# Eight transformer layers in one kernel: halved value products, loads before the barrier, divisions and statistics moved

## The diff under test

Eight edits. (1) The value product of a step whose columns begin in the first half, and that has no second one beside it, is issued in two halves of columns: one after the first two score products, one after the next two; the weights that place the row-maxima products become 4, 0, 4 instead of 2, 2, 4. (2) The pieces of units 0 to 3 are loaded inside the prepare stage, behind blocks 3 and 5; the wait for the stores moves from that stage's end to the core's queue. The loop over blocks is unrolled. (3) In a0, a1 and b1 six of the eight blocks are divided by VectorE within the core from two steps ahead of the last unit on, one every second step; tiles are laid out so that each operation covers four units. (4) The output bias is added to x by GpSimd in the core. (5) `bn_stats` of a block is taken right behind the addition that completes it, in the finish stage, in the experts' stage and, for the first layer, behind the loads of x, which come in four parts. (6) The finish stage has no loops, and the latent core no stand-in entries. (7) The latent core loads unit u+2 only where it wasn't loaded early. (8) The turn of a block in the experts' stage covers two more pairs.

```diff
+EARLY = {3: (0, 1), 5: (2, 3)}
+FIRST_UNITS = sum(EARLY.values(), ())
+DIVIDED = 6
...
-    parts = [... for part, cost in enumerate((2, 2, 4))]
+    parts = [... for part, cost in enumerate((4, 0, 4))]
...
# prepare stage, SyncE
+            for n in range(NB):
...
+                if n in EARLY:
+                    for half in range(2):
+                        sp.wait_ge(stored[half], store_done)
...
+                    for u in EARLY[n]:
+                        (load_latent_unit if latent else load_unit)(sp, A, scratch, u, loaded)
-            for p in range(2):
-                sp.wait_ge(stored[p], store_done * (NB // 2 + 1))
...
# core, SyncE
-            load(0)
-            load(1)
             move_maxima(0)
+            for half in range(2):
+                sp.wait_ge(stored[half], 16 * 6 * (NB // 2))
...
+                if u + 2 < UNITS and u + 2 not in FIRST_UNITS:
+                    sp.wait_ge(pv_done, NS * (u - 1))
+                    load_unit(sp, A, scratch, u + 2, loaded)
...
# core, GpSimd
+                    if s == TB and L["bias_out"] is not None and G <= u < G + NB:
+                        x = X[:, (u - G) * TB:(u - G + 1) * TB, :]
+                        nc.gpsimd.tensor_tensor(x, x, L["bias_out"][:, :].unsqueeze(1).broadcast_to([P, TB, P]), ALU.add).then_inc(x_biased, 1)
...
# core, TensorE
+                lo, hi = q0 if first else BW // 2, BW if second else BW // 2
                 for j in range(HG):
-                    mm = pe.matmul(acc[VW * j:VW * (j + 1), q0:BW], A["V"][u % 2][:, kt, j, :],
-                                   prob[:, s % RING_P, j, q0:BW], start=kt == 0, stop=last)
-                mm.then_inc(pv_done, 1)
+                    mm = pe.matmul(acc[VW * j:VW * (j + 1), lo:hi], A["V"][u % 2][:, kt, j, :],
+                                   prob[:, s % RING_P, j, lo:hi], start=kt == 0, stop=last and second)
+                if second:
+                    mm.then_inc(pv_done, 1)
...
+            def in_halves(s):
+                return len(values[s]) == 1 and steps[values[s][0] % NS][2] < BW // 2
...
                             if part == 0 and len(values[s]) > 1:
                                 value_at(u, values[s][0], general)
+                            elif part == 0 and in_halves(s):
+                                value_at(u, values[s][0], general, second=False)
                         elif values[s]:
-                            value_at(u, values[s][-1], general)
+                            value_at(u, values[s][-1], general, first=not in_halves(s))
...
# core, VectorE
+                    n, at_once = divmod(NS * u + s - DIVIDE_FROM, 2)
+                    if at_once == 0 and 0 <= n < DIVIDED:
+                        dve.wait_ge(st_read, st_no["output", 2 * (n // 2 * G + G) - 1] + 1)
+                        divider.divide(nc, dve, n, 0)
...
# finish stage, VectorE
+            for n in range(done, min(done + TB, NB)):
+                divider.divide(nc, dve, n, done)
+            for n in range(NB):
+                add(n)
+                if done + TB <= n + TB < NB:
+                    divider.divide(nc, dve, n + TB, done)
+                if n > 0:
+                    stats(n - 1)
+            stats(NB - 1)
...
# experts, VectorE
+            def take_stats(n):
+                dve.wait_ge(x_added, n + 2)
+                for t in range(TB):
+                    at = ds((n - 1) * TB + t, 1)
+                    nc.vector.bn_stats(C["stats"][:, at, :].rearrange("p a e -> p (a e)"), X[:, at, :].rearrange("p a e -> p (a e)"))
...
+                if k == LAG + 4 and not first(n):
+                    take_stats(n)
```

More of the change, by code:

```diff
@@ L136, in beside_of @@
 def beside_of(steps, rows):
-    parts = [(s, part, (BW - q0) * cost) for s, (_, _, q0, _) in enumerate(steps) for part, cost in enumerate((2, 2, 4))]
+    parts = [(s, part, (BW - q0) * cost) for s, (_, _, q0, _) in enumerate(steps) for part, cost in enumerate((4, 0, 4))]
     beside = [[[] for _ in range(3)] for _ in steps]
@@ L159, in beside_of, with load_unit, load_latent_unit @@
     return beside, early, parts[split_at][0]
+def load_unit(sp, A, scratch, u, loaded):
+    q = u % RING_Q
+    for h in range(2):
+        for first, count in ((0, 3), (3, 2), (5, 1)):
+            r0 = HALF * h + D * first
+            sp.dma_start(A["K"][q][r0:r0 + D * count, :, :],
+                         scratch["k"][u, h, 0:count, :, :, :].rearrange("c d r n -> (c d) r n")).then_inc(loaded[q], 16)
+        for t in range(NTERM):
+            r0 = HALF * h + D * t
+            sp.dma_start(A["Q"][q][r0:r0 + D, :, :], scratch["q"][u, h, Q_TERMS[t], :, :, :]).then_inc(loaded[q], 16)
+def load_latent_unit(sp, A, scratch, u, loaded):
+    q = u % RING_Q
+    for t in range(NTERM):
+        for name, dst, piece in (("ql", A["Q"], Q_TERMS[t]), ("kl", A["K"], K_TERMS[t])):
+            sp.dma_start(dst[q][D * t:D * (t + 1), :, :],
+                         scratch[name][u, :, piece, :].rearrange("(j d) n -> d j n", d=D)).then_inc(loaded[q], 16)
+        r0 = R_ROW + 4 * t
+        sp.dma_start(A["Q"][q][r0:r0 + 4, :, :],
+                     scratch["qr"][u, :, Q_TERMS[t], :].rearrange("(j d) n -> d j n", d=4)).then_inc(loaded[q], 16)
+        one = scratch["kr"][u // G, :, K_TERMS[t], :]
+        sp.dma_start(A["K"][q][r0:r0 + 4, :, :], one.unsqueeze(1).broadcast_to([4, HG, S])).then_inc(loaded[q], 16)
 def over_blocks(eng, first, ahead, rest_of):
@@ L182, in layernorm_all @@
 def layernorm_all(nc, X, C, dve, act_sem, sd_sem, chain, T):
[L184 to L187, removed]
+    _, mean, sd, rstd, t1, t2 = T
+    stats = C["stats"]
     chain.link(nc.vector.tensor_tensor(t1[:, :], stats[:, :, 1], stats[:, :, 4], ALU.add))
@@ L206, in attention_prepare @@
         psum = lambda name, dt=F32: ctx.enter_context(nc.psum_tensor(nm + name, [P, BW], dt))
[L208 removed]
+        T = [None] + [sb(n, [P, NT]) for n in ("mean", "sd", "rstd", "t1", "t2")]
         _, mean, sd, rstd, t1, _ = T
@@ L226, in attention_prepare @@
         turned = {n: sb("turned" + n, [r, BW]) for n, r in parts if n in roped}
-        pieces = {n: sb("pieces" + n, [r, 2, 3, BW], BF16) for n, r in parts}
+        pieces = A["pieces"]
         if suffix:
@@ L272, in _ @@
                         sp.dma_start(A["K"][b][at:at + MAX_ROWS, :, :], ones[:, :, :]).then_inc(ones_stored, 16)
[L273 to L286, removed]
@@ L287, in _ @@
-            for p in range(2):
-                sp.wait_ge(stored[p], store_done * (NB // 2 + 1))
+            for n in range(NB):
+                i, p = n // 2, n % 2
+                if not latent:
+                    for name in "qk":
+                        sp.wait_ge(third_ready[name], n + 2)
+                        for c in range(3):
+                            sp.dma_start(
+                                scratch[name][i * G:(i + 1) * G, :, c, :, :, p * BW:(p + 1) * BW].rearrange("u h d r n -> (u h) (d r) n"),
+                                pieces[name][:, p, c, :]).then_inc(stored[p], 16)
+                for dst, name, first, rows, entries in stores:
+                    sp.wait_ge(third_ready[name], n + 2)
+                    sp.dma_start(
+                        scratch[dst][i * entries:(i + 1) * entries, :, :, p * BW:(p + 1) * BW].rearrange("u r c n -> (u r) c n"),
+                        pieces[name][first:first + rows, p]).then_inc(stored[p], 16)
+                if n in EARLY:
+                    for half in range(2):
+                        sp.wait_ge(stored[half], store_done)
+                    if latent:
+                        sp.wait_ge(pads_ready, 2)
+                        sp.wait_ge(zeros_ready, RING_Q)
+                    for u in EARLY[n]:
+                        (load_latent_unit if latent else load_unit)(sp, A, scratch, u, loaded)
@@ L654, in attention_core @@
             low_ready, low_stored, floors_loaded = sem("low_ready"), sem("low_stored"), sem("floors_loaded")
-        loaded = [sem(f"loaded{b}") for b in range(RING_Q)]
+        loaded, stored = A["loaded"], A["stored"]
         v_loaded = sem("v_loaded")
@@ L690, in _ @@
         def _(sp):
[L691 to L700, removed]
             def move_maxima(v):
@@ L830, in output_of, with through_v @@
                 mm.then_inc(st_full, 1)
-            def through_v(u, s, general):
+            def through_v(u, s, general, first=True, second=True):
                 qb, kt, q0, diagonal = steps[s]
@@ L1047, in _ @@
         def _(sp):
[L1048 to L1066, removed]
-            def body(u, q, i):
[L1070 to L1075, removed]
+            for half in range(2):
+                sp.wait_ge(stored[half], 16 * 4 * (NB // 2))
+            def body(u, q, i):
+                if u + 2 < UNITS and u + 2 not in FIRST_UNITS:
+                    sp.wait_ge(pv_done, RING_P + NS * (u - 1))
+                    load_latent_unit(sp, A, scratch, u + 2, loaded)
             over_units(sp, body)
```

(123 more changed lines are left out.)

123 lines of the change are left out of this document (38 added, 85 removed).

## What the kernel has to compute

```python
x = x + attn_a0(layernorm(x));  x = x + moe0(layernorm(x))
x = x + attn_b0(layernorm(x));  x = x + moe0(layernorm(x))
x = x + attn_a1(layernorm(x));  x = x + moe1(layernorm(x))
x = x + attn_b1(layernorm(x));  x = x + moe1(layernorm(x))
# x: 4 x 1024 x 128 f32; 16 heads of 8 dimensions
# a0: causal, with biases.      b0: causal, latent q and kv, rotary part, scores clipped.
# a1: causal, scores clipped; p = e / (sum(e) + 1e-6) + 1e-8, divided by its sum again.
# b1: not causal, rotary, output bias.
# moe0: 15 relu experts of 128 (top 3) and a shared one; moe1: 8 gelu experts of 512
#       (highest 2*tokens of all scores) and a shared one; every expert computed for every token.
```

## Where the time went without the edit

| | |
|---|---|
| time, median of 3 runs | 4502.54 us (4492.24 to 4507.74) |
| the profiled execution: its time, its span | 4479.87 us, 4478.1 us |
| mean granted TensorE clock | 0.899 of full speed |
| busy: PE, DVE, ACT, POOL | 80%, 60%, 63%, 34% of the span |
| a0: last output copied by ScalarE, first division, first addition, first statistic of the next stage | 643.7, 645.4, 660.8, 674.5 us |
| a1: first division, first addition | 2415.2, 2468.3 us |
| exponentials of a0 and a1 (1536), idle before them | 645.6 us busy, 265.3 us |
| exponentials of b1 (1024), idle before them | 533.0 us busy, 139.5 us |
| expert stages: GpSimd's differences (832), ScalarE's two passes (832 each) | 1293 ns; 688 and 623 ns each |

### One profiled run, no edit

One profiled execution on the slowest core, in us unless ns is written; L12 is line 12 of the kernel. 1 busy time (PEld: TensorE's weight loads), 2 busy tenths in 40 slices (PEclk: granted clock), 3 DMA queues, 4 the chain that ended last, 5 costly groups with the idle time before them and its releaser, 6 DMA issues. The chain is left out here.

```text
span 4478.1 us, 68559 instructions
## 1 busy us (share of the span) xinstructions
PE 3603.7 (80%) x22280; PEld 1824.0 (41%) x22426; DVE 2702.5 (60%) x4383; ACT 2840.4 (63%) x5382; POOL 1524.0 (34%) x1662
## 2 busy tenths in 40 slices
PE   3888877965998797588885399994788888739998
PEld 2233335741222575233321377772122222237776
DVE  5776646444666644667764744446888888474444
ACT  3566655754887475266663278872577777628887
POOL 0121214742222275222221078881000000008887
PEclk8799987987999699799997599997799999959999
DMA  3010100014322000211000100002000000010000
GB/s 97 23 30 23 30 1 20 0 31 92 64 50 43 20 0 18 57 30 29 25 23 1 43 1 1 0 7 78 15 21 18 16 22 16 1 43 1 1 0 19
DMA packets 81822, 113.42 MB, mean 25 GB/s; under 512 B 25830, under 2 KB 59532, under 8 KB 80244
## 3 DMA queue, kind: packets, MB, share of 16 engines
q1 hardware_dynamic: 81144, 109.67, 9.3%
q0 software_dynamic: 384, 0.08, 0.0%
HBM read 79.26 MB, written 29.94 MB: 24 GB/s over the span
## 5 line engine op out<-in xcount | busy, mean ns | idle before, releaser
L1852 POOL TENSOR_TENSOR f_low<-f_hs,f_high 128x512 fp32r<-128x512 f32 x832 | 1073.7, 1293 | 503.3 <-ACT f_high L1803 466.8
L1838 DVE TENSOR_TENSOR f_hs<-f_h,f_psS 128x512 f32<-128x512 f32 x832 | 572.1, 688 | 713.2 <-ACT f_h L1809 708.3
L974 DVE TENSOR_REDUCE a_halfmax<-a_row 128x2 f32<-128x1024 f32 (+3 forms) x768 | 705.3, 955 | 307.0 <-PE a_row L813 154.2
L935 ACT ACTIVATE a_prob<-a_st 128x512 f32<-128x512 f32 (+3 forms) x1536 | 645.6, 497 | 265.3 <-PE a_st L873 264.4
L1809 ACT ACTIVATE f_h<-f_psH,f_b 128x512 f32<-128x512 f32 x832 | 572.6, 688 | 268.2 <-PE f_psH L80 268.1
L974 DVE TENSOR_REDUCE b_halfmax<-b_row 128x2 f32<-128x1024 f32 x512 | 601.4, 1220 | 133.3 <-PE b_row L803 133.3
L935 ACT ACTIVATE b_prob<-b_st 128x512 f32<-128x512 f32 x1024 | 533.0, 606 | 139.5 <-PE b_st L873 138.2
L1803 ACT ACTIVATE f_high<-f_hs 128x512 fp32r<-128x512 f32 x832 | 518.0, 623 | 1.5 <-DVE f_hs L1838 0.9
L873 PE MATMUL a_st<-a_Q,a_K 51*128 51x512 bf16 (+3 forms) x1536 | 359.5, 339 | 122.9 <-ACT a_prob L935 113.7
L78 PE MATMUL f_psY<-f_high,f_W2h 128*128 128x512 f32 x832 | 403.9, 485 | 2.6 <-POOL f_low L1852 2.6
L773 POOL TENSOR_SCALAR_AFFINE_SELECT a_prob<-a_prob 128x512 f32<-128x512 f32 x256 | 162.6, 635 | 608.6 <-ACT a_prob L935 608.6
(11 more groups left out here) (350 smaller groups left out, 4792.2 us busy)
## 6 DMA issues: line engine op xcount, KB each, us to landing
a_Q<-scratch_q SPq DMA_DIRECT2D x384, 32.0 KB
f_stage<-in_f_W SPq DMA_DIRECT2D x4, 2304.0 KB
b_Q<-scratch_ql SPq DMA_DIRECT2D x108, 64.0 KB
b_K<-scratch_kl SPq DMA_DIRECT2D x108, 64.0 KB
scratch_q<-a_piecesq SPq DMA_DIRECT2D x48, 128.0 KB
scratch_k<-a_piecesk SPq DMA_DIRECT2D x48, 128.0 KB
a_K<-scratch_k SPq DMA_DIRECT2D x64, 96.0 KB
b_Q<-scratch_q SPq DMA_DIRECT2D x192, 32.0 KB
```

The costliest lines, as they stand in the source:

```text
L935: nc.scalar.activation(prob[:, s % RING_P, j, q0:BW], st[n % ST][:, q0:BW], ACT.Exp, scale=scale).then_inc(st_read, 1)
L974: nc.vector.tensor_reduce(halfmax[:, v % 2, pr::HG // 2, qt, half], row[n % RS][:, :, 0:width], AX_X, ALU.max).then_inc(row_read, 1)
L1838: nc.vector.tensor_tensor(hs[:, k % RA, :], h[:, k % RA, :], psG[(NE * p + e) % 2][:, :], ALU.mult).then_inc(hs_ready, 1)
L1852: nc.gpsimd.tensor_tensor(low[:, k % RH, :], hs[:, k % RA, :], high[:, k % RH, :].bitcast(F32), ALU.subtract).then_inc(low_ready, 1)
```

## On the chip

The edit saved 5.0% of the run time.

| | before | changed |
|---|---|---|
| time, median of 4 runs each | 4504.85 us (4492.24 to 4507.74) | 4279.06 us (4270.10 to 4280.29) |
| ratio, 95% interval | | 0.950 (0.9477 to 0.9522) |
| profiled execution: time, span | 4479.87 us, 4478.1 us | 4280.29 us, 4278.2 us |
| busy: PE, DVE, ACT, POOL | 80%, 60%, 63%, 34% | 84%, 62%, 67%, 36% |

The kernel is 226 us faster, where 138 were forecast; the lower end of the range, 4310 us, stood for 195. The granted clock goes with them: its mean was 0.899 in the profiled execution of the kernel before, and 0.890 to 0.897 in the 14 executions of that kernel beside the experiments, which took 4487.57 to 4515.27 us.

The account below looks back on a forecast made before the run. No single engine was taken to bound the kernel: eight stages run one behind another. Finishing stages 93, loads 25, statistics 20 and cores 0 made 138 us, 4502 - 138 = 4364; predicted 4365 us, range 4310 to 4420.

Parts of the forecast that it names:

- the cores: Inside three attention cores: even spacing could shorten ScalarE's waits, but nearly full TensorE pays for halved products; 0, give or take 30.
- Finishing stages: Finish of four layers: six of eight divisions move into the core's last unit; a1 40+8, a0 and b1 20 each, b0 5; 93 us.
- Loads: Between last pieces and the core's first product: early loads remove the load, stores slip about 5 us; 6 a layer, 25 us.
- Statistics: Starts outside the finishing stages: five give 35 us at most, half taken back for lateness between pairs of experts; 20 us.
- statistics make VectorE late among the experts: Between pairs of experts: VectorE late by 1.1 us a block, with no slack on ScalarE; half the statistics gain taken back.

## Review

### Why the prediction was wrong

The main cause of the measured outcome is the spacing of the value products on TensorE in the attention cores. With the halved, spaced products alone the kernel before took 4388.99 us in place of 4504.25; with the new weights for the row-maxima products beside them 4368.40; that is 136 of the 226 us by the medians, and 109 of the 200 us that the traces show. The core of the seventh layer (b1), the one without a causal mask, took 778.3 us before, 706.7 changed, 707.7 with the halves alone on the kernel before, and 778.0 in the changed kernel with whole products.

The step that failed. The prediction priced the cores at zero, by saying that two products of 256 columns cost 2 x 394 ns where one of 512 cost 653, and that TensorE, nearly full, pays it. Both halves of that were wrong. The mean duration of one product is how long it is under way, while others run beside it; how long it keeps the next away is read from the distance of starts. Eight whole products held TensorE for 1.00 us, sixteen half ones issued one behind the other for 1.00 us too, and the spaced halves for 0.58 and 0.57 us. The spacing does cost 0.15 us a step, but TensorE had stood idle for 0.31 us in each step before. And TensorE was busy for 88% of b1's steady stretch (563 of 640 us) not because it was full: with 1336 more products it did the same work in 548 us. The page Perfetto Trace Analysis of the Trainium skill says, in its section Identifying the Most-Contended Engine, that the share of time in which matmuls are busy is not a good measure of how close a kernel is to the roofline, because pipelined matmuls look smaller in the trace. By that, 88% does not show that TensorE is full; this trace agrees, as the step of 2.67 us became one of 2.24 us on the same engine.

What happened in its place. A step before was a ping-pong. Three PSUM slots hold scores; TensorE filled them, stood 0.31 us for a free one, then gave 1.00 us to the value product and 0.2 to a row-maxima product, and ScalarE, whose four exponentials took 2.06 us, ran out and stood 0.51 us. The prediction quoted the sign of this (ScalarE idle for 139.5 us before b1's exponentials, waiting for TensorE) and let the wrong price cancel it. Halving the longest piece and putting it between the pairs of scores keeps both fed: ScalarE's idle time before b1's exponentials fell to 60.8 us, and the step is then held by VectorE's two reductions (2.26 us) or by TensorE itself. With both halves left at the old place ScalarE still waited 121.5 us for scores and b1's core took 783.0 us: it is the longest stretch of TensorE without a score product that counts, not the length of an instruction.

Finishing stages: right in mechanism, and in the size of the sum. Forecast 93 us, the traces show 93.0 (18.1, 10.9, 46.9 and 17.0 us in a0, b0, a1, b1, the statistics included). Six divisions vanish beside the core's last unit; b0 gained twice the 5 us forecast, the others a little less than their share. No run took this part by itself.

Loads: wrong in sign. Forecast 25 us to win, and the stretch from the first normalised tile to the core's first product grew by 11.8 us over four layers. The prediction did count the issues on SyncE's queue, but let them delay only the last stores, by 5 us. They also delayed stores in the middle: ScalarE waited 12.2 us in a0 for a buffer of pieces whose store stood behind 36 loads, and up to 21.5 us in b0. With the loads put back into the core the changed kernel took 4258.94 us, 20 us less than the 4279.06 of the change, and the four stretches were 25.3 us shorter. What is left of this edit, the unrolled loop over blocks and the wait for the stores behind the barrier instead of ahead of it, does help: with late loads the four stretches are 13.5 us shorter than before the change (362.9 against 376.4). No run separates these two. An issue took 0.33 to 0.35 us (six in 1.98, three in 1.04 us). The same page of the Trainium skill says in its section DMA Optimizations that balancing DMAs over the engines that can issue them may help where descriptor generation is the bottleneck, and that it may make sense to give loads to one such engine and stores to another; no run here tried either.

Statistics: forecast 20 us, found 7.5. The prediction counted five starts outside the finishing stages; there are four, the start of the kernel and three passages from experts to attention, and its 35 us is four times 32 x 0.276. These four gave 20.2 us (6.9 at the start, 13.3 behind the experts), but the routing stages gave back 10.2 us, 9.5 of them in the two long mixtures. In the first of these in the changed kernel, who waited for whom (us, times, longest):

```profile
PE f_psT L1524 <- DMA f_digits_f<-in_digits: 10.4, 1, 10.4
...
ACT f_W1h L1576 <- DMA f_stage<-in_f_W: 3.5, 1, 3.5
```

The statistics had covered the landing of the stage's loads; without them TensorE and ScalarE wait for the loads. What had been feared, that statistics make VectorE late among the experts, is small: first to last difference on GpSimd took 212.1, 212.8, 422.3 and 422.5 us before, 211.6, 212.5, 424.3 and 422.8 changed, 1.6 us in all where some 15 were charged. The kernel's end took 0.9 us more.

The direction was right, the size was not: the cores, put at nothing by a mis-read price, gave 111 us, against which 37 and 12.5 us of optimism in loads and statistics worked the other way. These errors partly cancelled; had only the cores been mis-sized, the miss would have been larger.

What stays open: 26 us of the gain lie between the profiled execution of the kernel before and the median of its runs; the runs show that the granted clock was lower in the longer ones, and no trace shows in which stage. In a0 and a1 the split of the 39 us between halves and weights is not settled. The mean clock of their cores was 0.91 and 0.92 before, 0.90 changed, 0.93 with whole products and 0.88 and 0.89 with the old weights; 0.02 of 0.90 over TensorE's 456 busy us is some 10 us a core (an estimate from these rows), as much as the differences read there. In b1's core the clock was 0.95 before, changed, with whole products and with the halves alone, so this doubt doesn't touch it. Why the weights help at all (the causal steps have unequal lengths) was not taken apart.

### What to carry to other kernels

Price a product on TensorE by the distance between starts, not by its duration, and where two engines each show small waits for the other in every step, look for the longest piece of work that stands between two hand-overs: cut it and spread it, without asking for less work. Before moving loads ahead of a barrier, count what else uses the same queue; a load that lands early is worth nothing if a store that somebody waits for stands behind it. Work that is taken from the head of a stage gains only as far as the stage's own loads have landed.

### What was not expected of the hardware

Cutting 32-column products of 512 moving columns into two of 256 cost nothing when issued back to back: 16 in 1.00 us against 8 in 1.00 us, with 23 to 43 us more of weight loads in b1's steady stretch (141.8 us before, 164.5 changed, 185.0 with the halves together); with the halves together the step stayed at 2.67 us all the same. And the loop-free queue mostly needed less time for the same stores: three issues took 2.01 to 2.38 us inside the loop of the first layer and 1.78 to 1.92 us unrolled with the loads in the core; with the early loads between them single groups took up to 2.57 us. That the loop is the cause was not tested by itself.
